# Scores of a cross attention formed twice in fp32r, in rows and in columns, with its keys formed one stage earlier

### What is the reference?

```python
def _L1_xattn_ref(x, latents, w_q, w_kv, w_out, b_out):   # x: the context, latents: layernorm(x)
    q = latents @ w_q.T
    k, v = jnp.split(x @ w_kv.T, 2, axis=-1)
    q = q.reshape(B, L, 16, 8); k = k.reshape(B, S, 16, 8); v = v.reshape(B, S, 16, 8)
    attn = jax.nn.softmax(jnp.einsum('blhd,bshd->bhls', q, k) * 8 ** -0.5, axis=-1)
    out = jnp.einsum('bhls,bshd->blhd', attn, v).reshape(B, L, 128)
    return out @ w_out.T + b_out
...
x = x + _L1_attn_ref(_layernorm(x), ...)
x = x + _L1_xattn_ref(ctx_1024, _layernorm(x), L1_xattn_w_q, L1_xattn_w_kv, L1_xattn_w_out, L1_xattn_b_out)
x = x + _L1_ffn_ref(_layernorm(x), ...)
```

### What was edited?

In `layer1_context` the queries are split in a high and a low fp32r part and spread by `sel` so that each group of four heads lies over all 128 partitions (`q4`); the keys are treated in the same way (`k4`). Scores are then formed twice from these parts, in fp32r: once in rows (`natural`), of which VectorE takes only the minimum, and once in columns (`turned_scores`), where a second matmul with `pick` subtracts the minimum, which was transposed, inside PSUM. The exponential reads the columns from PSUM and writes what the value matmul takes, so the subtraction on VectorE, the transposes of the probabilities and their copies go away. GpSimd takes over the placing of the values and the addition of the output bias. The units are staggered over six slots instead of four, and the slots are written out and not looped. Keys and values are formed at the start of `layer1_attention` (`context_keys`), where ScalarE and VectorE also copy and split them. What is left out below: declarations, the helpers that kept their operations, and the loops that went away.

```diff
+            def context_keys():
+                for c in range(2):
+                    mm = pe.matmul(psS[:, c, :], g.wk2[:], g.ctxT[:, c * 512:(c + 1) * 512], start=True, stop=True)
+                mm.then_inc(ck_done, 1)
+                for b in range(B):
+                    ps = psZ[:, b // 4, :] if b < 8 else psT if b < 12 else psO
+                    for j in range(2):
+                        mm = pe.matmul(ps[j * L:(j + 1) * L, b % 4 * P:(b % 4 + 1) * P], g.ctxT[:, b * L:(b + 1) * L], g.wv2[:],
+                                       start=True, stop=True)
+                mm.then_inc(cv_done, 1)
+                pe.wait_ge(sel_ready, 1)
+                pe.wait_ge(ck_lo_done, 1)
+                for G in range(G4):
+                    ps = psZ if G % 2 else psS
+                    if G == 1:
+                        pe.wait_ge(cv_kept, 3)
+                    elif G > 1:
+                        pe.wait_ge(ck4_kept, G - 1)
+                    for c in range(2):
+                        at = slice(c * 512, (c + 1) * 512)
+                        pe.matmul(ps[:, c, :], sel[:, 2, G, :], k_hi[:, at], start=True, stop=False)
+                        mm = pe.matmul(ps[:, c, :], sel[:, 3, G, :], k_lo[:, at], start=False, stop=True)
+                    mm.then_inc(ck4_done, 1)
...
             def first():
+                context_keys()
                 pe.wait_ge(line_loaded, 32)
-                pe.wait_ge(sel_ready, 1)
                 pe.wait_ge(low_zero, 1)
                 ln_in.turn(pe, 0, psM)
                 project(0)
                 spread_parts(0, 0)
+                pe.wait_ge(ck4_kept, G4)
 
...
+                act.wait_ge(ck_done, 1)
+                nc.scalar.copy(k_hi[:], psS[:].rearrange("p c s -> p (c s)")).then_inc(ck_hi_done, 1)
+                nc.scalar.activation(ck.pick[:], g.ident[:, 0:H].unsqueeze(2).to_broadcast([P, H, L]), ACT.Copy, scale=-1.0).then_inc(pick_set, 1)
                 act.wait_ge(sel_loaded, 16)
                 nc.scalar.copy(sel[:], sel_in[:]).then_inc(sel_ready, 1)
+                act.wait_ge(cv_done, 1)
+                for at, ps in ((slice(0, 8), psZ[:].rearrange("p c (b d) -> p (c b) d", d=D)), (slice(8, 12), psT[:].rearrange("p (b d) -> p b d", d=D)),
+                               (slice(12, 16), psO[:].rearrange("p (b d) -> p b d", d=D))):
+                    nc.scalar.copy(ck.v_rows[:, at, :], ps).then_inc(cv_kept, 1)
+                for G in range(G4):
+                    act.wait_ge(ck4_done, G + 1)
+                    nc.scalar.copy(ck.k4[:, G, :], (psZ if G % 2 else psS)[:].rearrange("p c s -> p (c s)")).then_inc(ck4_kept, 1)
...
+                v.tensor_reduce(ck.own[:], g.ident[:].rearrange("p (h r) -> p h r", h=4), AX.X, ALU.add).then_inc(own_set, 1)
+                v.tensor_reduce(ck.side[:], g.ident[:].rearrange("p (h r) -> p h r", h=2), AX.X, ALU.add).then_inc(own_set, 1)
+                dve.wait_ge(ck_hi_done, 1)
+                v.tensor_tensor(k_lo[:], psS[:].rearrange("p c s -> p (c s)"), k_hi[:].bitcast(F32), ALU.subtract).then_inc(ck_lo_done, 1)
...
-            def turn_probs(n, i):
-                pe.wait_ge(exp_done, n * BT - BT + i + 1)
-                if not (isinstance(n, int) and n == 1 and i == 0):
-                    pe.wait_ge(t_kept, n * BT - BT + i)
-                for q in range(PAIRS):
-                    mm = pe.transpose(psT[:, q, :], prob[:, i, q * P:(q + 1) * P], g.ident[:])
-                mm.then_inc(t_done, 1)
-
...
+            def spread(m, at, half):
+                if half == 0:
+                    pe.wait_ge(lo_done, m + 1)
+                if not (isinstance(m, int) and m == 0 and half == 0):
+                    pe.wait_ge(q4_kept, m * 2 + half)
+                for c in range(2):
+                    G = 2 * half + c
+                    pe.matmul(psA[:, c, :], ck.sel[:, 0, G, :], q_hi[:, at % 2, :], start=True, stop=False)
+                    mm = pe.matmul(psA[:, c, :], ck.sel[:, 1, G, :], q_lo[:, at % 2, :], start=False, stop=True)
+                mm.then_inc(spread_done, 1)
...
+            def natural(m, at, i):
+                    pe.wait_ge(q4_kept, m * 2 + 2)
+                    pe.wait_ge(kbd_ready, m + 1)
+                if not (isinstance(m, int) and m == 0 and i == 0):
+                    pe.wait_ge(low_done, m * 2 + i)
+                for G in range(G4):
+                    mm = pe.matmul(psS[:, G // 2, (G % 2) * S:(G % 2 + 1) * S], q4[:, at, G, i * P:(i + 1) * P], k_bd[:, at, G, :, :],
...
+            def turn_lows(n, m, at):
+                pe.wait_ge(low_done, m * 2 + 2)
+                pe.wait_ge(hi_done, upto(n, B))
+                pe.wait_ge(lo_done, upto(n, B))
+                if not (isinstance(m, int) and m == 0):
+                    pe.wait_ge(cols_kept, m)
+                for i in range(BT):
+                    mm = pe.transpose(psT[0:H, i * P:(i + 1) * P], low[:, at % 2, i, :], g.ident[:])
+                mm.then_inc(lowt_done, 1)
+            def turned_scores(m, at, half):
+                if half == 0:
+                    pe.wait_ge(cols_kept, m + 1)
+                for c in range(2):
+                    if half or not (isinstance(m, int) and m == 0):
+                        pe.wait_ge(exp_done, m * 4 + 2 * half - 1 + c)
+                    for k in range(2):
+                        pair = 4 * half + 2 * c + k
+                        cols = psZ[:, c, k * S:(k + 1) * S]
+                        pe.matmul(cols, k_bd[:, at, pair // 2, 2 * k:2 * k + 2, :], q4[:, at, pair // 2, :], start=True, stop=False)
+                        mm = pe.matmul(cols, ck.pick[:, 2 * pair:2 * pair + 2, :], low_cols[:, at % 2, :], start=False, stop=True)
+                    mm.then_inc(z_done, 1)
...
+            def slot(n, p, has):
+                if has(3):
+                    turn_lows(n, n - 3, (p - 3) % 4)
+                if has(2):
+                    natural(n - 2, (p - 2) % 4, 0)
+                if has(4):
+                    turn_values(n - 4)
+                if has(3):
+                    turned_scores(n - 3, (p - 3) % 4, 0)
+                if has(1):
+                    spread(n - 1, (p - 1) % 4, 0)
+                if has(2):
+                    natural(n - 2, (p - 2) % 4, 1)
+                if has(4):
+                    turn_rows(n - 4)
+                if has(0):
+                    if has(3):
+                        pe.wait_ge(cols_kept, n - 2)
+                    project(n)
+                if has(3):
+                    turned_scores(n - 3, (p - 3) % 4, 1)
+                if has(1):
+                    spread(n - 1, (p - 1) % 4, 1)
+                if has(3):
+                    values(n - 3, (p - 3) % 4, 0)
+                if has(4):
+                    output(n - 4)
+                if has(3):
+                    values(n - 3, (p - 3) % 4, 1)
+                if has(5):
+                    pe.wait_ge(y_used, upto(n - 3, B))
+                    if not has(4):
+                        ln.wait_kept(pe, n - 5)
+                    ln.turn(pe, n - 5, psM)
+            each(pe, slot)
...
-            def exps(n, i):
-                act.wait_ge(above_done, n * BT + i + 1)
-                if not (isinstance(n, int) and n == 0):
-                    act.wait_ge(t_done, n * BT - BT + i + 1)
-                nc.scalar.activation(prob[:, i, :], above[:, i, :, :].rearrange("p h l -> p (h l)"), ACT.Exp, scale=-1.0).then_inc(exp_done, 1)
-            def keep_t(n, i):
-                act.wait_ge(t_done, n * BT - BT + i + 1)
-                if not (isinstance(n, int) and n == 1):
-                    act.wait_ge(pv_done, n - 1)
-                nc.scalar.copy(probT[:, :, i, :], psT[:]).then_inc(t_kept, 1)
...
+            def keep_hi(n, at):
+                act.wait_ge(q_done, n + 1)
+                if not (isinstance(n, int) and n < 2):
+                    act.wait_ge(spread_done, n * 2 - 2)
+                nc.scalar.activation(q_hi[:, at % 2, :], psT[:, S:2 * S], ACT.Copy, scale=-SCALE).then_inc(hi_done, 1)
+            def keep_q4(m, at, half):
+                act.wait_ge(spread_done, m * 2 + half + 1)
+                if half == 0 and not (isinstance(m, int) and m < 4):
+                    act.wait_ge(z_done, m * 4 - 12)
+                nc.scalar.copy(q4[:, at, 2 * half:2 * half + 2, :], psA[:]).then_inc(q4_kept, 1)
+            def keep_lows(m, at):
+                act.wait_ge(lowt_done, m + 1)
+                if isinstance(m, int) and m < 2:
+                    act.wait_ge(cols_zero, 1)
+                else:
+                    act.wait_ge(z_done, m * 4 - 4)
+                nc.scalar.copy(low_cols[0:H, at % 2, :], psT[0:H, 0:S]).then_inc(cols_kept, 1)
+            def exps(m, half):
+                if not (isinstance(m, int) and m == 0):
+                    act.wait_ge(pv_done, m * 2 - 1 + half)
+                for c in range(2):
+                    act.wait_ge(z_done, m * 4 + 2 * half + c + 1)
```

(205 more changed lines are left out.)

121 lines of the change are left out of this document (17 added, 104 removed).

### What did one profiled run look like?

One profiled execution on the slowest core, in us unless ns is written; L12 is line 12 of the kernel. 1 busy time (PEld: TensorE's weight loads), 2 busy tenths in 40 slices (PEclk: granted clock), 3 DMA queues, 4 the chain that ended last, 5 costly groups with the idle time before them and its releaser, 6 DMA issues. The chain is left out here.

```text
span 1695.0 us, 39542 instructions
## 1 busy us (share of the span) xinstructions
PE 1497.4 (88%) x11574; PEld 1104.9 (65%) x11575; DVE 1156.6 (68%) x3609; ACT 1019.2 (60%) x2667; POOL 477.9 (28%) x732
## 2 busy tenths in 40 slices
PE   6999999999999786789999488888888869887798
PEld 4777777777777564578888355555555535555597
DVE  5776777677777487756666367777777639993465
ACT  5776777777777364656666256666666625553254
POOL 4333333333332244023332222222222012221033
PEclk9999999999999887899999789999999979997999
DMA  6000000000000300011111100000000000000000
GB/s 203 2 0 0 0 0 0 0 0 0 0 0 1 144 31 25 5 37 43 43 43 42 55 13 12 8 12 12 12 11 8 1 1 2 0 0 0 1 26 25
DMA packets 34214, 34.67 MB, mean 20 GB/s; under 512 B 5744, under 2 KB 29936, under 8 KB 33392
## 3 DMA queue, kind: packets, MB, share of 16 engines
q1 hardware_dynamic: 29808, 25.08, 4.6%
q0 software_dynamic: 4352, 8.92, 2.1%
HBM read 25.07 MB, written 8.91 MB: 20 GB/s over the span
## 5 line engine op out<-in xcount | busy, mean ns | idle before, releaser
L596 POOL TENSOR_SCALAR a_prob<-a_prob,a_inv 128x128 f32<-128x128 f32 (+1 forms) x256 | 126.5, 504 | 358.3 <-DVE a_inv L496 358.3
L430 ACT ACTIVATE a_prob<-a_psS,a_low 128x128 f32<-128x128 f32 (+1 forms) x512 | 210.0, 436 | 0.0
L486 DVE CUSTOM_DVE_ANT_0 a_psS<-a_psS,a_bias 128x128 f32<-128x128 f32 (+1 forms) x512 | 167.8, 390 | 44.9 <-PE a_psS L308 31.8
L1753 ACT ACTIVATE a_probT<-a_psZ 128x512 f32<-128x512 f32 x256 | 138.9, 595 | 90.2 <-PE a_psZ L1565 71.5
L1826 DVE TENSOR_REDUCE a_low<-a_psS 128x4 f32<-128x1024 f32 x128 | 156.2, 1221 | 52.9 <-remote 34.5
L421 ACT COPY a_probT<-a_psT 128x384 f32<-128x384 f32 x256 | 123.5, 482 | 94.9 <-PE a_psT L352 93.7
L352 PE MATMUL a_psT<-ident,a_prob 128*128 128x128 f32 x768 | 138.7, 290 | 2.9 <-ACT a_probT L421 2.8
L1311 POOL DMA_INDIRECT d_rows<-rows_dram,source x72 | 67.9, 943 | 194.7 <-PE e_psX L1393 143.3
L308 PE MATMUL a_psS<-a_qk 64*128 64x128 f32 (+1 forms) x1024 | 119.8, 353 | 1.7 <-ACT a_qk L413 0.7
L352 PEld LDWEIGHTS a_psT<-ident,a_prob 128*128 128x128 f32 x768 | 80.1, 140 | 54.3 <-issue 46.5
L430 ACT ACTIVATION_READ_ACCUMULATOR a_prob<-a_psS,a_low 128x1 f32 x512 | 113.4, 221 | 0.0
(11 more groups left out here) (329 smaller groups left out, 4161.4 us busy)
## 6 DMA issues: line engine op xcount, KB each, us to landing
sorted_out<-e_y SPq DMA_DIRECT2D x72, 64.0 KB, 1.5
in_lo<-in_gate_up SPq DMA_DIRECT2D x4, 1024.0 KB, 7.9
x<-in_x SPq DMA_DIRECT2D x8, 256.0 KB, 6.8
down<-in_down SPq DMA_DIRECT2D x1, 2048.0 KB, 15.0
rows_dram<-rows SPq DMA_DIRECT2D x8, 256.0 KB, 2.3
out<-x SPq DMA_DIRECT2D x8, 256.0 KB, 2.3
d_rows<-rows_dram,source POOLq DMA_INDIRECT x72
a_sel_in<-in_sel SPq DMA_DIRECT2D x1, 1024.0 KB
```

Source lines behind the costliest of these rows:

```text
L430: nc.scalar.activation(prob[:, 2 * (p % 4) + k, lo:hi], psS[:, u, lo:hi], ACT.Exp, bias=low[:, u, i:i + 1], scale=-1.0, accum_out=total[:, ...
L486: nc.vector.tensor_tensor_reduce(psS[:, u, lo:hi], psS[:, u, lo:hi], bias0[:, 2 * p + k, lo:hi], 1.0, LEAST, ALU.add, ALU.min, low[:, u, i ...
L596: nc.gpsimd.tensor_scalar(w, w, inv[:, 2 * (q % 2) + 1, i:i + 1], 1.0, ALU.mult, ALU.mult).then_inc(norm_done[1], 1)
L1753: nc.scalar.activation(probT[:, (p + half + 1) % 2, 2 * half + c, :, :].rearrange("p j s -> p (j s)"), psZ[:, c, :], ACT.Exp, scale=-1.0). ...
```

### What were the times without the change?

| stretch of the span, us | what runs | PE busy | DVE busy | ACT busy | POOL busy | granted TensorE clock |
|---|---|---|---|---|---|---|
| 1280 to 1300 | `layer1_attention`, steady | 18.02 | 14.73 | 12.74 | 6.39 | 1.00 |
| 1362 to 1380 | head of `layer1_context` | 11.15 | 3.30 | 1.40 | 3.76 | 0.69 |
| 1380 to 1400 | its first units | 16.14 | 11.44 | 8.24 | 3.80 | 0.89 |
| 1440 to 1480 | steady | 35.67 | 37.83 | 23.30 | 11.16 | 1.00 |
| 1520 to 1540 | its last units | 15.85 | 16.38 | 11.89 | 2.11 | 1.00 |

### What was expected?

It took VectorE to bound the units before, and TensorE's 6.9 us plus waits to make 7.8 us after; -32 + 3 - 10.5 + 1.5 = -38 us, so 1644 us, range 1626 to 1662 us.

### Faster or slower?

Run time went down by 2.3%.

The changed kernel takes 1642.71 us (median; 1641.68 to 1643.32), the kernel before 1681.51 us beside it. The ratio is 0.9767, with a 95% interval of 0.9754 to 0.9779: 39 us less.

The account below looks back on a forecast made before the run.

Parts of the forecast that it names:

- the units were put at 32 us less: Cross attention's units: each falls from 9.8 to 7.8 us, over 16 units, so 32 us less.
- VectorE sets the pace before: Cross attention's steady stretch, 1440 to 1480 us: VectorE is busy for 37.83 of 40 us, a unit follows after 9.79 us.
- VectorE alone would allow 7.0 us a unit: Cross attention unit: VectorE loses 2.45 us of subtractions and about 0.8 of copies and bias, gains a 0.4 us split.
- The prediction left open which way this would go: Layernorm's application, 832 ns beside GpSimd's work, may get slower or faster with GpSimd's new loads.
- TensorE is busy for 6.9 us, and the chain of waits makes 7.8 of it: Changed unit: TensorE busy an estimated 6.9 us, also waiting for transposed minima, exponentials and copies; 7.8 us taken for a unit.
- Second scores do not make TensorE's work grow: Cross attention unit: TensorE loses the probabilities' transposes, gains the spreading and second scores; estimated busy for 6.9 us.
- The head of the stage gives 10.5 us: Cross attention's head: forming of keys and values leaves it, from 1365.81 to 1376.34 us, 10.5 us less.
- A microsecond or two lost in the self attention's head: TensorE's 17.69 us wait hides most new work there; ScalarE's copies end a microsecond or two late, 1.5 us in the sum.
- Filling and draining, +3 us: Cross attention's ends: the deeper stagger costs about 3 us more of filling and draining, at a lower clock.

### Why was the prediction right, and where its steps missed?

The prediction was 1644 us, and the kernel takes 1642.7, where the kernel before takes 1681.5. The sum held in total; its terms and the reasons behind them held less evenly, and their misses offset each other: the units were put at 32 us less, filling and draining at 3 more, the head of the stage at 10.5 less and the self attention's head at 1.5 more, and they came to 32.0 less, 1.9 more, 8.9 less and 0.6 more.

**Main cause.** The kernel before was bound by VectorE in the cross attention: over twelve units of 9.89 us it was busy for 112.62 of 118.72 us. The change cut VectorE's work from 9.4 to 5.8 us a unit and, at the same time, TensorE's from 8.8 to 7.5 (105.51 us over twelve units, 75.32 over ten), although the scores are formed twice. A unit fell to 7.96 us, and the stretch from the first to the last reduction from 147.99 to 115.97 us: 32.0 of the 39 us. Two experiments hold the two sides apart. With only the scores of the kernel before made cheaper for TensorE (fp32r, no split) the same stretch took 147.75 us, so TensorE's relief alone, as far as its granted clock left it (0.83 to 0.87 in place of 1.00), gave the units nothing. With the subtraction put back on VectorE alone, in the changed kernel, a unit took 9.15 us and the kernel 1662.75, 20 us more. So about half of the gain hangs on that one operation, for the larger part by VectorE's work and for a smaller one by the scores that it holds longer: TensorE waited for VectorE's results for 5.7 us in seven units, 1.3 of them for the subtraction itself. The other side was not run: no kernel relieves VectorE alone and leaves TensorE at 8.8 us, nor is the deeper stagger tried by itself.

A smaller part may lie in the loop. Before, every fourth of the steady units took 10.3 us (from 1437.70 to 1448.00 us, for one) and the others 9.79; in the changed kernel, whose slots are written out, all take 7.9 to 8.0. That is 0.1 us a unit, about 1.5 us in all, and what in the loop costs it was not tried.

**VectorE sets the pace before: right.** The prediction read it from 37.83 busy of 40 us.

**VectorE alone would allow 7.0 us a unit: too high.** It took the subtractions, copies and bias addition from the whole unit of 9.8 us, of which VectorE was busy for 9.4, and left the rest as it was. VectorE's busy time is 5.8 us, 3.6 less than before and not 2.8. The copies and the bias addition were 1.2 us and not 0.8 (16 copies of 377 ns and 8 additions of 415 ns in eight units). Most of the remainder is the layernorm's application, a mean of 892 ns over eight steady units before and 566 ns after, two a unit, 0.65 us. It is slow where it meets GpSimd's spreading of the keys. The kernel before (timeline of its second profile; the first execution profiled was 16 us slower than the timed runs):

```profile
1432.57 0.38 DVE L2193 COPY c_v_bd<-c_v_rows 64x64 f32 x2
1432.77 1.95 POOL L2143 TENSOR_TENSOR c_k_bd<-c_kT,head_mask 128x1024 f32<-128x1024 f32 x1
1432.98 2.07 DVE L133 TENSOR_SCALAR c_ln_rows<-x,c_ln_moments,c_ln_power 128x128 f32 x2
```

One unit later the copy of the values meets it instead, and the layernorm's pair runs after it:

```profile
1442.56 1.91 POOL L2143 TENSOR_TENSOR c_k_bd<-c_kT,head_mask 128x1024 f32<-128x1024 f32 x1
1442.81 1.91 DVE L2193 COPY c_v_bd<-c_v_rows 64x64 f32 x2
1444.76 0.60 DVE L133 TENSOR_SCALAR c_ln_rows<-x,c_ln_moments,c_ln_power 128x128 f32 x2
```

The changed kernel:

```profile
1418.34 1.84 POOL L2327 TENSOR_SCALAR c_k_bd<-ck_k,ck_own 128x256 fp32r<-128x256 f32 x4
...
1419.20 1.06 DVE L133 TENSOR_SCALAR c_ln_rows<-x,c_ln_moments,c_ln_power 128x128 f32<-128x128 f32 x2
```

The pair takes 0.60 us where GpSimd is at rest, 2.07 us when it starts behind one instruction of 1.95 us, and 1.06 us among four shorter ones. The copy, 0.38 us when it starts ahead of GpSimd's instruction, took 1.91 us behind it; it is gone from VectorE in the changed kernel. The prediction left open which way this would go. The Trainium skill, in SBUF — State Buffer, section "Who interferes with whom", says that VectorE in its two-port mode and GpSimd lock each other out for a whole instruction, and counts `tensor_scalar` among the operations that can enter that mode; these rows agree: VectorE's pair ends 0.33 us after GpSimd's one long instruction (1435.05 and 1434.72 us).

**TensorE is busy for 6.9 us, and the chain of waits makes 7.8 of it: the number near, the reason wrong.** TensorE's work was sized too small, 6.9 us where the trace has 7.5, and there is little waiting on top of it: it is busy for 95% of a unit of 7.96 us. The run without the matmul that subtracts the minimum took 0.93 us of TensorE from a unit, and the unit fell by 0.92 us, to 7.04. Had waits set the pace, the unit would have shrunk by less than TensorE's work.

**Second scores do not make TensorE's work grow: right.** In fp32r a matmul of 512 columns follows the one before after 0.23 us, and one of 256 columns after 0.116 us; in float32 the kernel before records two passes for each, 0.43 us apart, so 0.86 us. The Trainium skill, in FP8 and Floating Point Precision, section "TensorE Precision Notes", counts four passes through the array for true float32 and speaks of a reduced precision that reads float32 and truncates it; 0.86 against 0.23, a factor of 3.7, agrees with that. An estimate from these intervals, for one unit: before, eight passes of scores and 16 transposes of probabilities, 8 x 0.43 + 16 x 0.116 = 5.3 us; after, both sets of scores, the subtraction and the spreading of the queries, 32 matmuls, 32 x 0.116 = 3.7 us. The scores by themselves did not get cheaper (3.4 us before); what TensorE saved is the transposes.

**The head of the stage gives 10.5 us: right for the keys, 1.6 us too much for the changed kernel.** With the keys' forming moved and nothing else, the stage's head fell from 15.64 to 5.68 us, 9.96 less, and the kernel took 1672.4 us where it had taken 1680.9. The changed kernel needs 1.0 us more in its head than that (6.71), 8.9 less than before, as queries are split and spread before the first scores. Keeping the keys in the head of the cross attention, in the changed kernel, cost 12 to 13 us.

**A microsecond or two lost in the self attention's head: wrong.** The head is not longer but shorter, 22.20 us in place of 23.08, as TensorE has a granted clock of 0.81 in it where it had 0.50, and the first projections take 1.13 us in place of 2.07. The rest of that stage is 1.4 us longer (377.26 and 375.82 us): its first 25 us have a granted clock of 0.72 in place of 0.81. Net the stage is 0.6 us longer, and that can't be put down to the keys: with the keys formed in the cross attention's head, and the rest changed, the stage took 399.44 us, against 399.46 in the changed kernel and 398.90 before.

**Filling and draining, +3 us: right for the draining, wrong for the filling.** The draining is 1.9 us longer (20.51 against 18.58 us, at a granted clock of 0.80 and 0.84). The filling is shorter: the first four units follow one another in 26.0 us in place of 37.2, 11.3 less, where four steady units give 7.7 less. The 3.5 us between them are luck for the forecast, as they stand in for units that shrank by 1.93 us and not by 2.0, and of which there are 15 intervals between the first and the last and not 16.

### What carries over to other kernels?

Count every engine's work in one steady unit before and after a change: the unit moves to the next fullest engine, as it moved here from VectorE (9.4 of 9.89 us) to TensorE (7.5 of 7.96). Where a second engine is close behind, as TensorE was with 8.8 of 9.89 us, a cheaper operation on it alone gave nothing here (147.75 us in place of 147.99), and relief of the fullest one alone should pay only down to the second; that last is argued and was not run. Preparation that depends on no result of the stage ahead belongs into an earlier wait of the engine that does it (here 8 us for the keys moved and nothing else). And before two profiles are subtracted, hold each profiled execution's own time against the timed runs: here one was 16 us off.

### What did the runs show of the hardware?

- With less for TensorE to do in the kernel before (scores in fp32r), its granted clock fell from 1.00 to 0.83 to 0.87 in the steady units, full speed being 2.4 GHz and the lower level 1.2, while it was busy for 75% of the time and its longest wait in a unit was 0.8 to 2.9 us (16.6 us in eight units, before the transposes of the layernormed rows). The cheaper work was partly given back in slower passes.
- With TensorE's earlier work in the self attention's head its granted clock was higher there (0.81 in place of 0.50) and lower in the next 25 us (0.72 in place of 0.81); the two other kernels with the changed head have 0.81, and 0.72 and 0.73. In the run with the keys moved and nothing else the head had 0.65 and the next 25 us kept 0.81. Why is open.
- In one profiled execution of the kernel before, VectorE sat idle for 34.5 us in 13 waits that nothing on its core ended, and the span was 16.4 us longer than in the next profile of the same program, which has none of them.
- Where GpSimd's instruction of 1.9 us over SBUF runs, VectorE's next copy or `tensor_scalar` pair ends 0.2 to 0.3 us after it (the copy takes 1.91 us in place of 0.38, the pair 2.07 in place of 0.60). With that work in four instructions of 0.46 us the pair took 1.06 us.
